# First cross-attention of a two-layer decoder: exponentials with keys in rows, value products in 32-column lanes, four groups of 512 tokens interleaved

## The edit

`xattn_stage` is written anew; the arithmetic of the reference stays.

- The loads, nine now with a second form of the mask that has keys in rows, are issued by SP in the attention stage (`Cross0.load`, ahead of `prefetch_up`).
- The loop goes. One plan over all four groups (`cross_plan`) mixes five stages of work: in round n the groups n+1 (`ty`, `wo`), n (`tx`, `q`), n-1 (`s`, maxima alone), n-2 (exponentials, value products, output) and n-3 (second normalization). Buffers of groups are doubled or tripled.
- Scores are computed twice: `s` as before, with tokens in rows, from which DVE takes only the maximum; and `sT`, with the 64 keys of two heads in rows and 512 tokens in columns. The maxima are negated and split by POOL into three bf16 parts (`np`), transposed (`mT`) and added to `sT` by a product with a selector (`sel`). ACT's exponential then writes `PT` with keys in rows; the transposes `tp` and `tb` and DVE's subtraction go.
- `pv` is one step per pair of heads: four products of 128 columns that add the denominators for the four tiles (`ones2`), each on another 32 output columns of the array, and one product of 512 columns with the values of the pair (`VB`), on 32 output columns as well. `rc` takes all reciprocals of a group at once, `rd` spreads them to the 16 columns of each head with a product (`spread`), and DVE multiplies (`yb`), which leaves y transposed, as `ox` needs it.
- ACT does the second normalization's result and the bf16 rows (`xb`, `x2`), from the deviation and a shift that POOL makes; POOL also adds the output bias and makes x1.
- Five PSUM banks serve as rings of three (scores) and two (others), three hold the numerators and the denominators.

```diff
+            X.load(sp, a)
...
+    def load(self, sp, a):
+
+        for to, name in ((self.wo, "Wo"), (self.wx_f, "WX"), (self.cT_f, "ctxT"), (self.mcol_i, "mask0c")):
+            sp.dma_start(to[...], a[name]).then_inc(self.loaded, 16)
+        for n, name in enumerate(("bq", "bk")):
+            sp.dma_start(self.bcol_f[:, n, :], a[name]).then_inc(self.loaded, 16)
+        for n, name in enumerate(("bv", "bo")):
+            sp.dma_start(self.brow_f[:, n, :], a[name].partition_broadcast(P)).then_inc(self.loaded, 16)
+        sp.dma_start(self.m_i[:, :, :], a["mask0"].partition_broadcast(P)).then_inc(self.loaded, 16)
...
+def cross_plan():
+
+
+    plan = [("ty", 0, 0), ("ty", 0, 1), ("k", 0, 0), ("k", 0, 1), ("wo", 0, 0), ("wo", 0, 1), ("v", 0, 0), ("v", 0, 1),
+            ("ty", 1, 0), ("ty", 1, 1), ("xb", 0, 0), ("xb", 0, 1), ("wo", 1, 0), ("wo", 1, 1), ("tx", 0, 0),
+            ("q", 0, 0), ("q", 0, 1), ("xb", 1, 0), ("xb", 1, 1)]
+    for n in range(1, XGROUPS + 2):
+        f, e, m, b, z = n + 1, n, n - 1, n - 2, n - 3
+        front = {0: [("ty", f, 0), ("ty", f, 1)], 1: [("tx", e, 0)], 2: [("wo", f, 0), ("q", e, 0)],
+                 3: [("wo", f, 1), ("q", e, 1)], 5: [("xb", f, 0)], 6: [("xb", f, 1), ("nm", b, 0)]}
+        back = {1: [("ln", z, 0)], 2: [("ln", z, 1)], 3: [("x2", z, 0)], 4: [("x2", z, 1)]}
+        for k in range(XPAIRS):
+            steps = [("sT", b, k), ("s", m, k)]
+            if k >= 2:
+                steps.append(("pv", b, k - 2))
+            plan += [x for x in front.get(k, []) + back.get(k, []) + steps if 0 <= x[1] < XGROUPS]
+        plan += [x for x in [("np", m, 0), ("pv", b, 6), ("pv", b, 7), ("nm", b, 1), ("rc", b, 0), ("mT", m, 0), ("rd", b, 0), ("rd", b, 1),
+                             ("ox", b, 0), ("ox", b, 1)] if 0 <= x[1] < XGROUPS]
+    z = XGROUPS - 1
+    return plan + [("ln", z, 0), ("ln", z, 1), ("x2", z, 0), ("x2", z, 1)]
...
+    RINGS = {"st": (0, 1, 2), "a": (3, 4)}
+    OF = {"k": "st", "v": "st", "s": "st", "sT": "st",
+          "ty": "a", "wo": "a", "tx": "a", "q": "a", "mT": "a", "rd": "a", "ox": "a"}
...
-            sp.dma_start(wo[:, :, :], a["Wo"]).then_inc(w_in, 16)
...
+            gather_heads(0)
+            pool.memset(sel[:, :, :, :], 0.0)
+            pool.memset(cuts[:, :, :], 0.0)
+            pool.memset(spread[:, :, :, :, :], 0.0)
+            pool.memset(ones2[:, :, :, :], 0.0)
...
+            for n in range(3):
+                ch.link(pool.affine_select(out=sel[:, :, :, :], in_=sel[:, :, :, :], compare_op=ALU.not_equal, fill=1.0,
+                                           base=-32 * n, pattern=[[-2, NP], [-1, 2], [0, SK]], channel_multiplier=1))
+            for t in range(J):
+                ch.done(pool.affine_select(out=spread[:, t, :, :, :], in_=spread[:, t, :, :, :],
+                                           compare_op=ALU.not_equal, fill=1.0, base=-32 * t,
+                                           pattern=[[-8, KD], [-1, 8], [0, HD]], channel_multiplier=1))
+            ch.wait()
+            pool.sem_inc(pool_set, 1)
...
+            def spread_of(n, g, h):
+
+                p, j = g % 2, slice(2 * h, 2 * h + 2)
+                pool.wait_ge(var_ready[n], 2 * g + h + 1)
+                ch.link(pool.tensor_scalar(rstd[n][p][:, j], mv[n][p][:, j, 1], LN_EPS, None, ALU.add))
+                ch.link(pool.tensor_tensor(rstd[n][p][:, j], rstd[n][p][:, j], half[:, j], ALU.pow))
+                ch.link(pool.tensor_tensor(shift[n][p][:, j], mv[n][p][:, j, 0], rstd[n][p][:, j], ALU.mult))
+                pool.tensor_scalar(shift[n][p][:, j], shift[n][p][:, j], -1.0, None, ALU.mult).then_inc(rstd_ready[n], 1)
...
+                if what == "np":
+                    drained(pool, ("s", g, NP - 1))
...
+                    ch.link(pool.tensor_scalar(negm[:, :, :], mxs[g % 2][:, :, :], -1.0, None, ALU.mult))
+                    ch.link(pool.tensor_copy(m(0), negm[:, :, :]))
+                    ch.link(pool.tensor_tensor(rest[:, :, :], negm[:, :, :], m(0), ALU.subtract))
+                    ch.link(pool.tensor_copy(m(1), rest[:, :, :]))
+                    pool.tensor_tensor(m(2), rest[:, :, :], m(1), ALU.subtract).then_inc(parts_ready, 1)
...
+                if what == "xb":
+                    act.wait_ge(rstd_ready[0], 2 * g + k + 1)
...
+                        last = act.activation(xb[:, j, :], xr[0][p][:, j, :], ACT.Identity,
+                                              bias=shift[0][p][:, j:j + 1], scale=rstd[0][p][:, j:j + 1])
...
+                if what == "sT":
+                    filled(act, step)
+                    if NP * g + k >= NPT:
+                        act.wait_ge(pv_done, NP * g + k + 1 - NPT)
+                    act.activation(PT[(NP * g + k) % NPT][:, :], R[:, bank, :], ACT.Exp, bias=kbias[:, batch(g):batch(g) + 1],
+                                   scale=float(HD) ** -0.5).then_inc(free[bank], 1)
...
-                        ch.link(dve.tensor_reduce(top, sc3, AX_X, ALU.max))
-                        dve.tensor_tensor(sub[:, k % 2, :, :], sc3, bcast(top, 2, SK), ALU.subtract
-                                          ).then_inc(free[bank], 1)
...
+                    dve.tensor_reduce(mxs[p][:, k // 2, HH * (k % 2):HH * (k % 2) + HH],
+                                      R[:, bank, :].rearrange("p (h c) -> p h c", c=SK), AX_X, ALU.max
+                                      ).then_inc(free[bank], 1)
...
+                if what == "rc":
+                    dve.wait_ge(pv_done, NP * (g + 1))
+                    if g:
+                        filled(dve, ("rd", g - 1, 1))
+                    dve.reciprocal(rd[:, :], R[:, DEN, 0:P]).then_inc(den_read, 1)
+                if what == "rd":
+                    filled(dve, step)
+                    if g >= 2:
+                        filled(dve, ("ox", g - 2, 1))
+                    dve.wait_ge(num_read, KD * g + k + 1)
+                    dve.tensor_tensor(yb[p][:, k, :], num[:, k, :], R[:, bank, :], ALU.mult).then_inc(free[bank], 1)
...
+                if what == "sT":
+                    m, h = k // 4, 2 * (k % 4)
+                    pe.matmul(R[:, bank, :], KBD[:, b, m, h:h + 2, :].rearrange("p h c -> p (h c)"), q1[g % 3][:, m, :],
+                              start=True, stop=False)
+                    if opens(g):
+                        pe.matmul(R[:, bank, 0:P], G.ident_b[:, :], causal[:, :], start=False, stop=False)
+                    if k == 0:
+                        drained(pe, ("mT", g, 0))
+                    pe.matmul(R[:, bank, :], sel[0:96, k, :, :].rearrange("p u c -> p (u c)"), mT[p][:, :],
+                              start=False, stop=True).then_inc(ready[bank], 1)
+                if what == "pv":
+                    c, lane, pt = k // 4, k % 4, PT[(NP * g + k) % NPT]
+                    pe.wait_ge(kv_ready, 2)
+                    drained(pe, ("sT", g, k))
+                    if k == 0 and g:
+                        pe.wait_ge(den_read, g)
+                    if lane == 0 and g:
+                        pe.wait_ge(num_read, KD * (g - 1) + c + 1)
+                    for t in [(lane + 1 + n) % J for n in range(J)]:
+                        pe.matmul(R[32 * t:32 * t + 32, DEN, 0:P], ones2[:, k, :, :].rearrange("p r h -> p (r h)"), pt[:, t * P:(t + 1) * P],
+                                  start=(k == 0), stop=(k == NP - 1))
+                    pe.matmul(R[32 * lane:32 * lane + 32, NUM[c], :], VB[:, b, k, :, :].rearrange("p u d -> p (u d)"), pt[:, :],
+                              start=True, stop=True).then_inc(pv_done, 1)
+                if what == "rd":
+                    pe.wait_ge(den_read, g + 1)
+                    for t in range(J):
+                        mm = pe.matmul(R[:, bank, t * P:(t + 1) * P], spread[:, t, k, :, :].rearrange("p h d -> p (h d)"),
+                                       rd[:, :], start=True, stop=True)
+                    mm.then_inc(ready[bank], 1)
...
-                    if what == "tp":
-                        pe.wait_ge(exp_done, 2 * J * i + k + 3)
-                        for m in range(4):
-                            c = 512 * (k % 2) + m * P
-                            mm = pe.transpose(R[:, bank, m * P:(m + 1) * P], pr[:, k // 2, c:c + P], G.ident_f[:, :])
-                    if what == "pv":
...
-                        for m in range(HH):
-                            mm = pe.matmul(R[:, bank, m * 2 * VW:(m + 1) * 2 * VW], pT[:, j, m // 4, m % 4, :],
-                                           VBD[:, ds(b2, 1), m, :].rearrange("p o c -> p (o c)"), start=True, stop=True)
```

More of the change, by code:

```diff
@@ new lines, with __init__, __getitem__ @@
+class Banks:
+    RINGS = {"st": (0, 1, 2), "a": (3, 4)}
+    OF = {"k": "st", "v": "st", "s": "st", "sT": "st",
+          "ty": "a", "wo": "a", "tx": "a", "q": "a", "mT": "a", "rd": "a", "ox": "a"}
+    def __init__(self, plan):
+        self.at, self.count, turn = {}, [0] * 8, {ring: 0 for ring in self.RINGS}
+        for step in plan:
```

(75 more changed lines are left out.)

546 lines of the change are left out of this document (284 added, 262 removed).

## The computation

```
x1 = layernorm(x + attn(x) @ Wo_attn)
q  = bf16(x1) @ bf16(Wq) + bq          # 16 heads of 16
k  = bf16(ctx) @ bf16(Wk) + bk         # 64 keys
v  = bf16(ctx) @ bf16(Wv) + bv
s  = where(causal[1024, 64] & (mask > 0), (q . k) / 4, -inf)
x2 = layernorm(x1 + bf16(softmax(s) @ v) @ bf16(Wo) + bo)
```

## Where the time went without the edit

| | us |
|---|---|
| median of 3 runs | 1788.98 (1788.1 to 1793.88) |
| the profiled execution | 1783.67 |
| its span, first to last instruction | 1781.9 |
| PE busy | 1345.0 (75%) |
| PE weight loads | 885.3 (50%) |
| DVE busy | 734.7 (41%) |
| ACT busy | 533.3 (30%) |
| POOL busy | 393.6 (22%) |
| mean granted TensorE clock | 0.82 of full |

### Profiler output for the unedited kernel

How to read it: one execution, slowest core, us unless ns; L and a number is a source line. 1 busy time by engine, 2 the same in 40 slices (tenths; PEclk the granted TensorE clock), 3 DMA queues, 4 the chain that set the end, 5 groups by cost and what they waited for, 6 DMA issues and landing times. The chain is left out here.

```text
span 1781.9 us, 23224 instructions
## 1 busy us (share of the span) xinstructions
PE 1345.0 (75%) x6640; PEld 885.3 (50%) x6640; DVE 734.7 (41%) x2037; ACT 533.3 (30%) x1037; POOL 393.6 (22%) x668
## 2 busy tenths in 40 slices
PE   6588888887467777689999999766657753994860
PEld 2243343442255556566766767553345522773750
DVE  3666565661434443112222222645524621431644
ACT  1166565665332332112222222114211100220210
POOL 4322222210100000600000000714411274006025
PEclk9589898998656666889999999787875876996985
DMA  2970000000000006201111110300040031444443
GB/s 106 335 278 2 1 0 1 0 1 14 28 0 0 0 0 240 92 24 33 36 33 34 33 33 17 91 8 22 0 179 0 25 127 68 131 143 141 131 135 96
DMA packets 74349, 117.49 MB, mean 66 GB/s; under 512 B 8016, under 2 KB 63312, under 8 KB 71312
## 3 DMA queue, kind: packets, MB, share of 16 engines
q1 hardware_dynamic: 59280, 85.94, 14.1%
q0 software_dynamic: 9216, 25.18, 4.4%
q10 hardware_dynamic: 5760, 5.25, 0.8%
HBM read 66.01 MB, written 50.33 MB: 65 GB/s over the span
## 5 line engine op out<-in xcount | busy, mean ns | idle before, releaser
L463 ACT ACTIVATE att_PT<-att_ST 128x1024 f32<-128x1024 f32 (+1 forms) x192 | 148.3, 810 | 104.7 <-PE att_ST L576 58.5
L1145 ACT ACTIVATE f_work<-f_bank,f_ub 128x128 f32<-128x128 f32 x320 | 87.2, 384 | 250.7 <-PE f_bank L1409 244.6
L495 DVE CUSTOM_DVE_ANT_0 att_junk<-att_RB,att_causal_q 128x128 f32<-128x128 f32 (+3 forms) x256 | 120.9, 488 | 67.5 <-PE att_RB L558 55.9
L1398 PE MATMUL f_bank<-wu_up,f_work 128*128 x320 | 145.8, 599 | 0.7 <-DVE f_work L1234 0.7
L1418 PE MATMUL f_bank<-wd_down,f_work 128*128 x640 | 144.8, 379 | 0.9 <-ACT f_work L1145 0.9
L558 PE MATMUL att_RB<-att_kT,att_qT 96*128 96x512 bf16 (+3 forms) x384 | 127.3, 375 | 18.3 <-DVE att_mx L495 7.7
L1418 PEld LDWEIGHTS f_bank<-wd_down,f_work 128*128 128x128 f32 x640 | 118.5, 190 | 15.6 <-issue 1.2
L573 PE MATMUL att_ST<-att_qT,att_kT 128*128 128x512 bf16 (+3 forms) x384 | 113.8, 362 | 1.8 <-DVE ysc_y L510 1.0
L1110 POOL DMA_INDIRECT wu_up<-Yd,f_pos x32 | 31.5, 985 | 367.2 <-DMA Yd<-f_work 358.0
L2433 PE MATMUL f_bank<-w_w,f_xT 128*128 x384 | 98.9, 402 | 16.8 <-issue 9.1
L1240 DVE COPY f_work<-f_bank 128x512 f32<-128x512 f32 x80 | 55.4, 692 | 124.6 <-PE f_bank L1398 124.6
(11 more groups left out here) (401 smaller groups left out, 2326.2 us busy)
## 6 DMA issues: line engine op xcount, KB each, us to landing
Xd<-g_zero SPq DMA_DIRECT2D x1, 12288.0 KB, 53.4
f_xin<-Xd SPq DMA_DIRECT2D x48, 256.0 KB
Yd<-f_yo SPq DMA_DIRECT2D x48, 256.0 KB
wu_up<-up_w SPq DMA_DIRECT2D x9, 1024.0 KB, 18.0
wd_down<-down_w SPq DMA_DIRECT2D x9, 1024.0 KB, 17.8
Xd<-g_zero SPq DMA_DIRECT2D x1, 5120.0 KB, 16.7
f_work<-Xd SPq DMA_DIRECT2D x40, 128.0 KB, 2.0
Yd<-f_work ACTq DMA_DIRECT2D x40, 128.0 KB, 1.7
```

Source lines behind the costliest of these rows:

```text
L463: act.activation(buf[:, :, 0:w], ST[:, 2 * (k % 2):2 * (k % 2) + 2, 0:w], ACT.Exp, scale=float(HD) ** -0.5).then_inc(exp_done, 1)
L495: dve.tensor_tensor_reduce(junk[:, k % RING, 0:w], RB[:, bank, 0:w], G.causal_q[:, 512 - w:512], 1.0, LOWEST, ALU.add, ALU.max, to).then_i ...
L1145: last = act.activation(hT[:, m, :], bank[:, TB_ + m // 4, (m % 4) * P:(m % 4 + 1) * P], ACT.Gelu, bias=ub[:, ds(e, 1), m])
L1398: mm = pe.matmul(bank[:, UB + n, :], xT[:, u % 2, kk, :], W.up[:, ds(e, 1), kk, 512 * n:512 * n + 512].rearrange("p o c -> p (o c)"), star ...
```

## Forecast, written ahead of the run

A chain with no full engine was taken to bound the stage; 30 + 18.5 + 94.3 + 11 + 8.9 = 162.7 us against 237.1, 74.4 less, so 1709 for the profiled execution and 1714 for the median, range 1692 to 1730.

## On the chip

| | before | after |
|---|---|---|
| median, us | 1788.39 (1782.66 to 1793.88) | 1704.0 (1699.94 to 1715.89) |
| profiled execution, its span | 1783.67, 1781.9 | 1707.03, 1705.3 |
| the stage, in that execution | 237.1 | 154.7 |
| PE busy, PEld, DVE, ACT, POOL | 1345.0, 885.3, 734.7, 533.3, 393.6 | 1304.8, 835.9, 699.9, 527.1, 449.7 |

A forecast was written before the change was run, and what follows sets the result against it.

The forecast's parts named there:

- Set-up: Stage start to first score: 30 us, was 35; POOL's masks, selectors and spreaders are late next, ending near 460.
- Loads: Nine loads on SP's queue in the attention stage: the 9.9 us wait at the stage's start goes.
- Round 1: PE's 10.3 us at clock 0.66, 15.5, then POOL's split of the maxima 2.1 and transposes 1: 18.5 us.
- Rounds 2 to 5: PE sets the rounds: 86.8 us at clock 0.92 is 94.3, plus 8 and 3 us of waits that do not hide.
- Tail: After the last product: copy, bias, sum, statistics, POOL chains, normalizations, 8 us, and 0.9 to the next stage's first load.
- Column step: Four sums and one value product on lanes of PE: 1.3 us with the switch, between bounds 0.99 and 1.9.
- the sum with 5 us more: Column steps, if TensorE drains at either end of a mode change: 0.15 us dearer each, the whole 5 us longer.
- Rival 1, hand-offs: Hand-offs, not PE, set the rounds; POOL's norm chains laid bare, 8 us per round: 32 more, 1746; chance 0.14.
- 3 us for rounds 4 and 5: Short rounds: ACT meets the second normalization before POOL has its deviations; exponentials and PE wait, 3 us.
- Rival 2, the clock: Clock does not hold: at 0.66 rounds 2 to 5 take 131.5 us, 37 more, 1751; chance 0.14.
- Rival 3: Column products one behind another at 1.2 GHz in the 32 value steps: 118 us more, 1832, slower; chance 0.05.
- Interleaving: Steps of groups mixed in rounds: ACT, DVE and POOL work can hide behind PE's 27 us in rounds 2 and 3.

The follow-up runs named there:

- 0.90 in one experiment: Kernel after with column steps in pairs and the second normalization put later in a round: stage 144.95 us, median 1695.51 us, ratio to before 0.948.
- 1.00 in another: Kernel after with POOL's set-up in the attention stage, x1 by DVE, column steps in pairs and later second normalization: stage 131.98 us, median 1681.4 us.
- The pairs: Kernel after with the column steps of two pairs of heads taken together, eight sums, then two value products: stage 149.25 us, median 1701.34 us.
- the serial kernel: Kernel after with its list of steps written group after group, nothing interleaved: stage 233.6 us, median 1786.23 us, ratio to before 0.998.

## Review

### Why the prediction was right or wrong

- *Outcome and size.* By the medians 75 us less was forecast, and 84 measured; of the stage 74.4 and 82.3.
- *Set-up, 30 us forecast, 32.7 measured.* POOL as what is late next: right, with the selects ahead of the first score and the set-up's end at 459.3 (near 460 forecast). That end is luck in part: the selects took 8.2 us rather than 7.1 and the memsets 4.5 rather than 3.9, the small operations and waits some 3 rather than 5. The part behind it was short by 3.0 us. 1.4 of them are the Wo product of group 1: 4.9 us as priced, 6.28 as measured, since PE had waited 9.94 us and was at 1.2 GHz. 1.2 are the query product with its casts, 1.8 us forecast, 3.0 from 472.02 to the first score.
- *Loads.* "The 9.9 us wait goes" is true of the wait; the early loads are worth 3.2 us, as POOL's own set-up covers most of the rest when they come late.
- *Round 1, 18.5 forecast, 19.2 measured, for another reason.* POOL's x1 stands in the forecast's load of POOL as "subtraction" and has no term in round 1; it takes 4.9 us a group and stands ahead of the split of the maxima, so that 7.2 us follow PE's last score where 3.1 were forecast. The 0.66 clock forecast for PE's part was too low (1.00), and this part took 12.0 us rather than 15.5. The two misses cancelled, which is luck.
- *Rounds 2 to 5, 94.3 + 11 forecast, 93.0 measured: the step that failed.* The forecast divided PE's 86.8 us by 0.92, the mean of the attention. The window of these rounds reads 0.99; by that, 6.6 of the 12.3 us go. The rest: PE was busy 83.3 us rather than the 87.7 that are left, and the waits were 9.7 rather than 11. The mean of the attention is made of stretches at or near 1.00 and of stretches far below it behind PE's waits. Two neighbouring windows of before show it: PE is busy 1.86 of 4 us in one, and the next reads 0.59.

```profile
340.00:344.00 4.00, 1.86 (x14) 0.70 (x14) 1.19 (x4) 2.50 (x4) 1.14 (x5) 0.98 0.00 0
344.00:348.00 4.00, 4.00 (x18) 1.25 (x17) 2.43 (x10) 2.05 (x2) 0.00 (x0) 0.59 0.00 0
```

In after only the first few us of round 2, behind the wait of 6.59 us, are below 1.00; rounds 3 to 5, with waits of 1.34 us at most, stay at it. That does not make a rule: with the same waits round 5 ran at 0.90 in one experiment and at 1.00 in another. Rounds of 28.2, 23.3, 22.4 and 19.1 us stand against 32, 26, 26 and 21.
- *Tail, 8.9 forecast, 9.9 measured.* DVE's sum beside POOL's bias addition took 0.9 us more than alone, for which the forecast had no term.
- *Column step, 1.3.* Measured 1.30 with the switch. Its parts hold as well: 0.97 for the value product, 0.24 for the sums, 0.09 for the switch. The Trainium skill (TensorEngine Tiling (Array Packing), Key Properties) has a change of mode drain TensorE. The rows show a gap of 0.09 us on the way into the lanes and none on the way out, both within the 1.3, so the sum with 5 us more is not borne out.
- *Rival 1, hand-offs.* Its 32 us did not come, but its wait did, where the forecast had put 3 us for rounds 4 and 5: ACT waits for POOL's deviations 2.69 and 0.49 us in round 4 and 3.80 in round 5, and PE loses 1.34 by the last. The 0.66 that PE loses in round 4 is a wait for DVE. The pairs laid more of both bare.
- *Rival 2, the clock.* Out: one value product on one lane, three banks in a ring, and 1.00 in rounds 3 to 5. The rule of the Trainium skill on which it leaned (TensorE: Matmul & The Clock Gate, A second HAM failure mode: psum-queue depth-cycling) did not show here.
- *Rival 3.* Out with it: neither condition, a clock of 1.2 GHz or a step over 1.3, came.
- *Interleaving.* The sum credited it with all that hides; the serial kernel shows that it is the whole gain but 3.5 us.

### What to carry to other kernels

Where a stage is a chain with no full engine, price the order before the operations: the same operations in group order were worth 3.5 us, interleaved 82. Take a clock from stretches whose waits are like those forecast rather than from a stage's mean, and keep a range for it: here the same waits once gave 0.90 and once 1.00. Once PE bounds a round, count how far below it the next engine lies before making PE cheaper: 16 us saved on PE were worth 5.5, and 4.3 more when the second normalization had been moved out of its way.
